# Three gather passes: 24 edge tiles of each fetched row by row from SyncE and ScalarE

## What was changed

In each of the three passes the last tile of every fourth group, 24 tiles in all, is no longer gathered by GpSimd. SyncE and ScalarE read its 128 row numbers into registers, eight at a time, and issue one DMA per row: SyncE rows 0 to 71, ScalarE rows 72 to 127, spread over the four groups before the tile is due. The row numbers come from DRAM at the start of the pass by a transposing load. The source pass's ring grows from 9 to 12 groups, as in the other two.

Three more edits come with it. The layer 1 edge terms stay in SBUF, the layer 2 terms are stored chunk by chunk inside the stage that makes them and loaded during the stage before the second attention layer. The cutoff stage is folded into the start of the convolution pass. One stage places 42 instead of 48 edge tiles for the later reordering; the remaining 6 move to a later stage.

```diff
-RING2 = 9
-LAG2 = (RING2 * GROUP - (NT - 1) - GROUP + 1) // GROUP
+HAND = 4
+HAND_TILES = NTG // HAND
+HAND_LAST = HAND_TILES * HAND - 1
+HAND_TURN = RING // HAND
+HAND_PARTS = (72, 80, 96, 112, P)
-PLACED_ROWS = {"h1": 48, "x1": 70}
+PLACED_ROWS = {"h1": 42, "x1": 70}
...
+def by_hand(g, r):
+    return r % HAND == HAND - 1 and not (isinstance(g, int) and g > HAND_LAST)
+
+def hand_part(g, r, turn):
+    ahead = (HAND - 1 - r) % HAND or HAND
+    place = (r + ahead) % RING // HAND
+    return HAND - ahead, g + ahead, place, turn + (r + ahead) // RING
+
+def hand_numbers(nc, eng, column, hand_idx, ready):
+    with nc.allow_non_contiguous_dma(reason="a word per row, once"):
+        for place in range(HAND_TURN):
+            first = (place + 1) * HAND * GROUP - 1
+            eng.dma_start(hand_idx[place:place + 1, :].rearrange("o (n p) -> o n p", p=P), column(slice(first, (HAND_LAST + 1) * GROUP, RING * GROUP)).rearrange("p (o n) -> o n p", o=1)).then_inc(ready, 16)
+
+def hand_rows(eng, regs, hand_idx, place, turn, rows, to, table, limit, ready):
+    for i in range(*rows, GROUP):
+        eng.load(regs, hand_idx[place:place + 1, bass.ds(turn * P + i, GROUP)])
+        vs = [eng.snap(v, min_val=0, max_val=limit - 1) for v in regs]
+        for j in range(GROUP):
+            eng.dma_start(to[i + j:i + j + 1, :], table[bass.ds(vs[j], 1), :]).then_inc(ready, 16)
...
 # relation pass (the source pass alike)
-                    for j in range(GROUP):
+                    for j in range(GROUP - 1 if by_hand(g, r) else GROUP):
                         at = (r * GROUP + j) * D
                         pool.indirect_dma_start(x[:, at:at + D], None, d.rel_table[:, :],
...
+            @block.sync
+            def _(sp):
+                hand_numbers(nc, sp, lambda t: d.rel_tile[:, t], hand_idx, hand_idx_ready)
+                sp.wait_ge(hand_idx_ready, 16 * HAND_TURN)
+                def rows(g, r, turn):
+                    if not (isinstance(g, int) and g < RING):
+                        sp.wait_ge(o_ready, (g - LAG) * PART + 1)
+                    hand_rows(sp, regs, hand_idx, r // HAND, turn, (0, HAND_PARTS[0]), hand_place(r), d.rel_table, N_REL * NR, hand_ready[r // HAND])
...
+                def rows(g, r, turn):                                          # ScalarE
+                    part, h, place, t = hand_part(g, r, turn)
+                    if not (isinstance(h, int) and h < RING):
+                        act.wait_ge(o_ready, (h - LAG) * PART + 1)
+                    hand_rows(act, regs, hand_idx, place, t, HAND_PARTS[part:part + 2], hand_place(place * HAND + HAND - 1), d.rel_table, N_REL * NR, hand_ready[place])
                 def index(g, r, turn):
                     if not (isinstance(g, int) and g < RING):
-                        act.wait_ge(x_ready[r], turn * (16 * GROUP))
-                        act.sem_inc(landed, 1)
+                        group_landed(g - RING, r, turn)
                     nc.scalar.copy(idx[r][:], m.rel_tile[:, bass.ds(g * GROUP, GROUP)]).then_inc(idx_ready, 1)
+                    rows(g - RING, r, turn - 1)
...
 # convolution pass, SyncE: rows between attribute loads
+    SP_PARTS = (0, 16, 32, 48, HAND_PARTS[0])
+                    if not (isinstance(h, int) and h < SETS_X):
+                        sp.wait_ge(prod_ready, h - SETS_X + 3)
+                    hand_rows(sp, regs, hand_idx, place, t, SP_PARTS[part:part + 2], hand_place(place * HAND + HAND - 1), d.conv_table, NR, hand_ready[place])
                 def load_attr(g, r, turn):
                     sp.wait_ge(f_ready, g + 1)
                     sp.dma_start(attr[r % 2][:], d.attr12_T[:, bass.ds(g * (GROUP * P), GROUP * P)]).then_inc(attr_ready[r % 2], 16)
+                    rows(g - 3, (r - 3) % RING, turn - (r < 3))
...
 # convolution pass, GpSimd: no wait for VectorE at the start
-                    if isinstance(g, int) and g < SETS_X:
-                        pool.wait_ge(zeroed, 2)
...
 # edge terms
-        terms = [sb(f"terms{l}", [P, TX * H]) for l in range(2)]
+        terms = [m.terms, m.agg[:, 0:TX * H]]
-                for l in range(2):
-                    sp.dma_start(d.terms[l], terms[l][:]).then_inc(stored, 16)
+                def store_terms(n):
+                    at = slice(n * CH * H, (n + 1) * CH * H)
+                    sp.wait_ge(copied, n * 2 + 2)
+                    sp.dma_start(d.terms2[:, at], terms[1][:, at]).then_inc(stored, 16)
-                sp.dma_start(terms[:], d.terms[l - 1]).then_inc(terms_ready, 16)
+                if kind == "h1":
+                    sp.dma_start(m.terms[:], d.terms2).then_inc(terms_ready, 16)
```

More of the change, by code:

```diff
@@ L506, in _ @@
                     load_attr(n)
+                sp.wait_ge(pads_ready, 1)
+                sp.dma_start(d.terms2[:, TP * H:TX * H], terms[1][:, TP * H:TX * H]).then_inc(stored, 16)
                 for n in range(NCH):
@@ L515, in _ @@
                             load_x((k + 2) // CT + 1)
+                for n in range(NCH - 2, NCH):
+                    store_terms(n)
                 for b in range(2):
                     sp.wait_ge(row_stored[b], 16 * (NCK // 2))
-                sp.wait_ge(copied, NCH * 2)
-                for l in range(2):
-                    sp.dma_start(d.terms[l], terms[l][:]).then_inc(stored, 16)
-                sp.wait_ge(stored, 32)
+                sp.wait_ge(stored, 16 * (NCH + 1))
             @block.gpsimd
@@ L532, in _ @@
                 for l in range(2):
-                    nc.vector.memset(terms[l][:, TP * H:TX * H], 0.0)
+                    ins = nc.vector.memset(terms[l][:, TP * H:TX * H], 0.0)
+                ins.then_inc(pads_ready, 1)
                 def types(n):
@@ L716, in phase_attention @@
         flag = [sb(f"flag{b}", [GROUP * H, P + 1]) for b in range(2)]
-        terms = sb("terms", [P, TX * H])
+        terms = m.terms
         slot_terms = [sb(f"slot_terms{b}", [P, GROUP, H]) for b in range(2)]
@@ L2037, in phase_conv_messages, with hand_place, wait_landed @@
     x_ready = [sem(f"rows_gathered{b}") for b in range(SETS_X)]
+    hand_ready = [sem(f"hand_rows_gathered{b}") for b in range(HAND_TURN)]
+    hand_idx_ready = sem("hand_rows_numbered")
+    SP_PARTS = (0, 16, 32, 48, HAND_PARTS[0])
+    assert SETS_X > HAND and SETS_X % 2 == 0 and HAND == 4
+    def hand_place(r):
+        return x[r % SETS_X][:, GROUP - 1, :]
+    def wait_landed(eng, g, r, turn):
+        b, hands = r % SETS_X, sum(by_hand(None, q) for q in (r % SETS_X, r % SETS_X + SETS_X))
+        used = range(r % SETS_X, r + 1, SETS_X)
+        eng.wait_ge(x_ready[b], turn * (16 * (2 * GROUP - hands)) + 16 * (GROUP * len(used) - sum(by_hand(None, q) for q in used)))
+        if by_hand(g, r):
+            eng.wait_ge(hand_ready[r // HAND], turn * (16 * P) + 16 * P)
     idx_ready = sem("index_ready")
@@ L2048, in phase_conv_messages @@
     iota_ready = sem("iota_ready")
+    step = sem("cut_step")
+    arg_ready = sem("argument")
+    sin_ready = sem("sine")
+    w_loaded = sem("weights_loaded")
+    src_loaded = sem("sources_loaded")
+    rel_loaded = sem("relation_rows_loaded")
+    turn = 2.0 * np.pi
     with ExitStack() as ctx:
@@ L2078, in _ @@
             def _(sp):
+                regs = [sp.alloc_register(f"sp_conv_{j}") for j in range(GROUP)]
+                def rows(g, r, turn):
+                    part, h, place, t = hand_part(g, r, turn)
+                    if isinstance(h, int) and h > HAND_LAST:
+                        return
+                    if not (isinstance(h, int) and h < SETS_X):
+                        sp.wait_ge(prod_ready, h - SETS_X + 3)
+                    hand_rows(sp, regs, hand_idx, place, t, SP_PARTS[part:part + 2], hand_place(place * HAND + HAND - 1), d.conv_table, NR, hand_ready[place])
                 def load_attr(g, r, turn):
@@ L2125, in _ @@
             def _(act):
+                regs = [act.alloc_register(f"act_conv_{j}") for j in range(GROUP)]
+                def rows(g, r, turn):
+                    part, h, place, t = hand_part(g, r, turn)
+                    if isinstance(h, int) and h > HAND_LAST:
+                        return
+                    if not (isinstance(h, int) and h < SETS_X):
+                        act.wait_ge(prod_ready, h - SETS_X + 3)
+                    hand_rows(act, regs, hand_idx, place, t, HAND_PARTS[part:part + 2], hand_place(place * HAND + HAND - 1), d.conv_table, NR, hand_ready[place])
                 def index(g, r, turn):
@@ L2128, in index @@
                     if not (isinstance(g, int) and g < SETS_X):
-                        per = 2 * turn - 1 if r < SETS_X else 2 * turn
-                        act.wait_ge(x_ready[b], per * (16 * GROUP) + 16 * GROUP)
+                        wait_landed(act, g - SETS_X, (r - SETS_X) % RING, turn - (r < SETS_X))
                     nc.scalar.copy(idx[b][:], m.src_tile[:, bass.ds(g * GROUP, GROUP)]).then_inc(idx_ready, 1)
```

(153 more changed lines are left out.)

119 lines of the change are left out of this document (46 added, 73 removed).

## The program it belongs to

```python
# attention, twice: the edge's own part of the score comes from attributes and type ("terms")
alpha = a_i[dst] + a_j[src] + terms(edge_attr_16, edge_type_7)     # softmax over the edges of dst
out = segment_sum((x @ Ws)[src] * alpha, dst)
# convolution
W = (rbf @ W_radial.T) * (0.5 * (cos(dists * (PI / CUTOFF)) + 1.0))[:, None]
agg = segment_sum((x @ W_node.T @ W_lin1.T)[src] * W, dst)
# relations
m = segment_sum(einsum('nd,rde->rne', h, weight)[edge_type, src], dst)
# source sums: edges ordered by their other end
out = segment_sum(gated[col] * edge_values[:, None], row)
```

## The kernel as it stood

| what | value |
|---|---|
| time, median of 3 | 7134.99 us |
| profiled execution: own time, span | 7123.88 us, 7122.1 us |
| GpSimd busy | 4825.6 us (68%) |
| TensorE, VectorE, ScalarE busy | 72%, 63%, 28% |
| granted TensorE clock, mean | 0.795 |
| convolution pass, GpSimd's first to last gather | 3394.0 to 4383.9 us |
| relation pass, the same | 4896.9 to 5875.6 us |
| source pass, the same | 6006.5 to 6993.6 us |

### Its profile

One profiled execution on the slowest core, in us unless ns is written; L12 is line 12 of the kernel. 1 busy time (PEld: TensorE's weight loads), 2 busy tenths in 40 slices (PEclk: granted clock), 3 DMA queues, 4 the chain that ended last, 5 costly groups with the idle time before them and its releaser, 6 DMA issues. The chain is left out here.

```text
span 7122.1 us, 102749 instructions
## 1 busy us (share of the span) xinstructions
PE 5109.5 (72%) x20814; PEld 3653.4 (51%) x20971; DVE 4473.1 (63%) x9596; ACT 2027.3 (28%) x6582; POOL 4825.6 (68%) x4846
## 2 busy tenths in 40 slices
PE   6778998957788898666677776997555655556562
PEld 3355655535555555445666666444444444444442
DVE  8667777777577777787444444334444456666666
ACT  1356666614466666323000000221000003000004
POOL 0667777755777777675777775774777775777772
PEclk8779999978799999876555555998777777777776
DMA  1754444412545544223111111443333334333333
GB/s 45 124 175 136 135 135 136 135 47 60 165 134 136 136 134 136 69 65 105 30 31 31 31 31 46 141 147 124 105 106 105 105 105 147 106 106 105 105 106 105
DMA packets 451252, 734.50 MB, mean 103 GB/s; under 512 B 113058, under 2 KB 305018, under 8 KB 449557
## 3 DMA queue, kind: packets, MB, share of 16 engines
q0 software_dynamic: 205312, 458.44, 24.0%
q1 hardware_dynamic: 237829, 266.10, 12.5%
q10 hardware_dynamic: 7908, 7.82, 0.3%
HBM read 610.57 MB, written 121.43 MB: 103 GB/s over the span
## 5 line engine op out<-in xcount | busy, mean ns | idle before, releaser
L766 POOL DMA_INDIRECT at_x<-table,at_idx x1664 | 1574.7, 946 | 620.5 <-issue 533.1
L1369 POOL DMA_INDIRECT order<-pay,pos x784 | 895.8, 1143 | 596.2 <-issue 239.1
L839 PE MATMUL at_psO<-at_x,at_main 128*128 128x273 f32 x3328 | 1006.9, 426 | 180.1 <-DVE agg L1029 179.6
L2229 POOL DMA_INDIRECT rel_ring<-rel_table,rel_idx x784 | 741.2, 945 | 309.0 <-issue 236.4
L2860 POOL DMA_INDIRECT source_ring<-gated_rows,so_idx x784 | 749.5, 956 | 271.2 <-issue 235.8
L2073 POOL DMA_INDIRECT conv_x<-conv_table,conv_idx x784 | 752.2, 959 | 265.3 <-issue 238.6
L2879 PE MATMUL so_psO<-source_ring,so_hot 128*128 x1664 | 595.7, 534 | 424.4 <-DVE source_sums L2931 364.0
L2250 PE MATMUL rel_psO<-rel_ring,rel_hot 128*128 x1664 | 586.7, 530 | 407.4 <-ACTq L2265 252.9
L839 PEld LDWEIGHTS at_psO<-at_x,at_main 128*128 128x128 f32 x3328 | 584.0, 194 | 557.8 <-issue 449.4
L1029 DVE TENSOR_TENSOR agg<-agg,at_psO 128x273 f32 x1664 | 725.7, 436 | 208.6 <-DVE agg L1029 176.2
L2879 PEld LDWEIGHTS so_psO<-source_ring,so_hot 128*128 128x128 f32 x1664 | 450.5, 278 | 569.6 <-issue 469.9
(11 more groups left out here) (508 smaller groups left out, 7721.1 us busy)
## 6 DMA issues: line engine op xcount, KB each, us to landing
at_place<-places SPq DMA_DIRECT2D x208, 256.0 KB, 3.6
rel_table<-cr_rows SPq DMA_DIRECT2D x50, 1024.0 KB
at_x<-table,at_idx POOLq DMA_INDIRECT x1664
pj_x<-table SPq DMA_DIRECT2D x20, 640.0 KB, 5.4
order<-pay,pos POOLq DMA_INDIRECT x784
conv_x<-conv_table,conv_idx POOLq DMA_INDIRECT x784, 2.4
rel_ring<-rel_table,rel_idx POOLq DMA_INDIRECT x784, 2.7
source_ring<-gated_rows,so_idx POOLq DMA_INDIRECT x784, 2.7
```

Source lines behind the costliest of these rows:

```text
L766: pool.indirect_dma_start(x[b][:, j, 0:TABW], None, d.table[0:NR, :], bass.IndirectOffsetOnAxis(ap=idx[b][:, j:j + 1], axis=0)).then_inc(x ...
L839: ins = nc.tensor.matmul(psO[j % BANKS][:, 0:AGG], main[b % 2][:, j, :], x[b][:, j, 0:AGG], start=True, stop=True)
L1369: pool.indirect_dma_start(d.order[0:TP * P, :], bass.IndirectOffsetOnAxis(ap=m.pos[:, t:t + 1], axis=0), m.pay[:, t, :], None).then_inc(m. ...
L2229: pool.indirect_dma_start(x[:, at:at + D], None, d.rel_table[:, :], bass.IndirectOffsetOnAxis(ap=idx[r][:, j:j + 1], axis=0)).then_inc(x_r ...
```

## Forecast, written ahead of the run

GpSimd was taken to bound the three message passes. Saving 90 us there plus 13, 4 and 11 us at boundaries made 118 us off 7135, so about 7020 us, range 6985 to 7075.

## On the chip

Run time went up by 1.0%.

The changed kernel takes 7210.45 us, the median of 3 runs (7204.68 to 7211.46), against 7134.99 us: a ratio of 1.0102, 95% interval 1.0088 to 1.0116. It is slower by 1%, where a gain of 1.6% was forecast.

The account below looks back on a forecast made before the run.

Parts of the forecast that it names:

- the price of a row on SyncE: In the three passes: SyncE issues a row in 0.35 to 0.45 us against 0.54 us available, so it keeps up.
- ScalarE's half of the step: In the three passes: ScalarE has 56 rows per 38.7 us, 0.69 us a row, and keeps up at 0.35 to 0.45.
- the 30 us hoped for: In each message pass: 24 tiles fewer for GpSimd at 1.25 us each, 30 us a pass, 90 us for three.
- each hand-fetched tile lands before its turn: In the three passes: SyncE and ScalarE deliver in time; late tiles may give a little back, range 6985 to 7075 us.
- GpSimd bounds the passes and the others have slack: In all three message passes: GpSimd fetches 784 tiles one after another at 1.25 us each; other engines have slack.
- The boundaries: Three boundaries shorten: layer 1 terms 13 us, layer 2 about 4 us, before the convolution pass some 11 us.
- The counter-case: In the passes: a row costs SyncE 0.81 us, 1400 us a pass, kernel about 8350 us; chance of slower 0.10.

## Looking back

### Why the prediction was wrong

The prediction had 118 us off: 90 from three passes, each spared 24 gathers of GpSimd, and 28 from stage boundaries. Measured were 75 us more, 7210.45 us against 7134.99.

**The step that failed is the price of a row on SyncE.** SyncE has to issue 72 rows of a hand-fetched tile (one fetched row by row) in the 38.7 us that GpSimd needs for its 31 tiles between two such tiles, 0.54 us a row, and the prediction put a row at 0.35 to 0.45 us, so that SyncE would keep up. That went by how long an issue lasts, with eight rows sharing a register load; the issue, 0.225 us, is less than half of the price. Rows did follow one another by 0.41 us, but the loading and checking of the next eight row numbers adds over 1 us to every eight: 0.54 us a row, the whole budget. With 1 us between tiles and 5 us more where the loop turns, every third tile, it is 41.1 us a tile, 0.57 us a row. The main cause of the loss is this: in the changed kernel SyncE issues rows for 986.8 us of the 1028.7 us relation pass without ever waiting for room, and the pass ends 26.7 us after its last row. With 64 rows on SyncE in place of 72 the kernel took 7040 us, 170 us less; with all 72 rows, but SyncE loading row numbers once for each stretch of rows, 7039 us; with no rows by hand at all 7098 us.

The Trainium skill, Perfetto Trace Analysis, section "What "DMA-bound" means", lists an issuing engine's track that is solid with DMA slices as a bound of its own, apart from the DMA engines. The trace agrees in part: SyncE's queue sets the pass while the DMA engines are busy 36% of the time, as before, but its track isn't solid with DMA slices, 0.225 of 0.57 us a row; the rest is register work between them.

**ScalarE's half of the step held.** With 56 rows, and still with 64, it kept up. With 72 rows on ScalarE and 56 on SyncE it needed about 42 us a tile, and the kernel took 7248 us.

**A pace just over the budget took more than the gain.** SyncE's rows for 24 tiles took 986.8 us in the relation pass, 7.2 us more than all of GpSimd's gathers in the kernel before (979.6 us), so the 30 us hoped for were gone. Rows began 15.2 us after GpSimd's first gather, because row numbers had to be loaded first, and 26.7 us of work stood behind the last tile, 15.0 us more than before: 7.2 + 15.2 + 15.0 = 37.4 us lost. A queue that has no slack never makes up a late start. In the convolution pass, where SyncE also issues an attribute load in each group, it is 42.7 us a tile and 66.6 us lost.

**That each hand-fetched tile lands before its turn** failed with the price. The tiles landed late and, as ScalarE reports groups in order, each held back those behind it: in the relation pass ScalarE stood 17.9 us between two index copies in which it had 7.4 us of rows to issue.

**That GpSimd bounds the passes and the others have slack** was right for two of three. With 64 rows on each queue, so that both kept up, the convolution pass was shorter by 31.4 us and the relation pass by 30.1 us than in the same kernel without rows, as the 24 x 1.25 = 30 us said. The source pass was not, 1015.8 against 1013.7 us. VectorE, 66% busy there, goes round with hardly a wait: 9.55 us a group, 104 groups, 993 us. Its idle third is mostly its own register loads and address work. That VectorE sets this pass is read from the traces; no kernel with a lighter VectorE was run. So even with rows in time one of the three terms of 30 us was missing: that kernel took 7040 us, and 95 us came off where 118 were forecast.

**The boundaries**: 28 us forecast, 32.0 us measured up to the convolution pass. That the sum came so close is in part luck: the first attention layer starts 9.2 us earlier (371.3 in place of 380.5 us) where 13 were forecast, the way from there to the second layer's first gather is 9.5 us shorter where 4 were forecast, and from there to the convolution pass it is 13.3 us where 11 were.

**The counter-case**, a kernel slowed to 8350 us because a row costs SyncE 0.81 us, named the right mechanism, a row costing SyncE more than its share, but took the price from one spacing in another loop; at 0.57 us it is 7210. A slower kernel was given too small a chance, 0.10: the estimate left only a sixth to a third of the budget free, and in the trace of the kernel before SyncE issued no DMA whose row number it had to load first.

### What to carry to other kernels

Work moved to a queue that looks empty has a budget per turn of the pacing engine; sum all that the queue does in a turn, register loads, limits, waits and the turn of the loop, and not the issue alone. Leave slack, for a queue that runs at the pacing engine's own rate passes every late start on to the end. And an engine that shows idle time has slack only where it waits for another engine in that time: what it spends between its own instructions is part of its cycle.

The Trainium skill, DMA: Bandwidth & Descriptors, section "Rules for kernel authors", says that spreading DMAs over several engines saves nothing but sequencer issue time. Sequencer time was what ran short here, and the even split over two queues, 64 and 64 rows, is where spreading paid: 7040 us against 7210 with 72 and 56.

### What the runs showed of the hardware

A DMA of one row of 1 KB issues in 0.225 us on SyncE and 0.222 us on ScalarE, but with its address in a register it follows the one before by 0.41 us. Loading eight numbers from SBUF into registers takes SyncE 0.69 us, and with the check of their limits over 1 us. With the numbers loaded once for 72 rows, rows follow one another by 0.34 us. SyncE's loop costs some 5 us at its turn, of which one gap of 2.8 us stands right at the branch and one of 2.1 us before the first load behind it; what fills them wasn't tried. The changed kernel's instruction queue moved 470 packets against 145 before the change, so the fetching of instructions may have a part in it; that isn't shown.
